# Moving VectorE's side work inside the period of a decoder-layer kernel

## The edit

VectorE's normalisation of the cross rows becomes a plain multiplication by the inverse sum; the identity is added later by GpSimd, to two 128x128 blocks for each sequence, after the transposes (the row sum used for the mean gets 1 added to it for that). In periods 4 to 11, 15, 20, 21 and 25 `between(p)` runs ahead of `invert_sums(p)` instead of behind it. The sums of the feed-forward weights go from period 18 to period 15, and GpSimd's add of the identity to these weights from period 17 to 13.

```diff
@@ VectorE, cross_normalise
                 for m in range(2):
-                    own = ident_pad[:, (1 - m) * P:(3 - m) * P]
-                    last = dve.scalar_tensor_tensor(energy[:, b, m, :], energy[:, b, m, :], xinv[:, b, m:m + 1],
-                                                    own, ALU.mult, ALU.add)
+                    last = dve.tensor_scalar(energy[:, b, m, :], energy[:, b, m, :], xinv[:, b, m:m + 1], None,
+                                             ALU.mult)
                 last.then_inc(energy_done, 1)
@@ VectorE, between and the loop over periods
+            READY = (4, 5, 6, 7, 8, 9, 10, 11, 15, 20, 21, 25)
+                if p == 15:
+                    sum_weights()
                 if p == 18:
-                    sum_weights()
                     add_attention(B0)
...
+                if p in READY:
+                    between(p)
                 invert_sums(p)
-                between(p)
+                if p not in READY:
+                    between(p)
@@ GpSimd, centre_mix and between
                 pool.wait_ge(mix_copied, b + 1)
-                pool.tensor_scalar(nmean[:, b, :], msum[:, b, :], -1.0 / DM, None, ALU.mult).then_inc(mix_mean, 1)
+                pool.tensor_scalar(nmean[:, b, :], msum[:, b, :], 1.0, -1.0 / DM, ALU.add,
+                                   ALU.mult).then_inc(mix_mean, 1)
+                for k in range(2):
+                    own = mix_T[:, b, k, k * P:(k + 1) * P]
+                    pool.tensor_tensor(own, own, ident, ALU.add).then_inc(mix_own, 1)
                 pool.wait_ge(mix_mean, b + 1)
+                pool.wait_ge(mix_own, 2 * b + 2)
...
-                if p == 17:
+                if p == 13:
                     add_own()
```

More of the change, by code:

```diff
@@ L208, in build @@
             sem(n) for n in ("xm_ready", "x2_summed", "x2T_ready", "x2T_copied"))
-        mix_mean, mix_centred = sem("mix_mean"), sem("mix_centred")
+        mix_mean, mix_own, mix_centred = sem("mix_mean"), sem("mix_own"), sem("mix_centred")
         own_added, ff_ready, ff_copied, lmax_done, lexp_done, gate_step, lora_done = (
```

## The program it belongs to

```
x = layernorm(x + attention(x, w_qkv, w_o))       # 16 heads of 128, rope, window of 64
query = ctx @ Wq.T + bq
key   = ctx @ Wk.T + bk
att   = softmax(query @ key.T, axis=-1)           # 256 x 256 in each sequence
x = layernorm(x + x @ att.T)                      # features mixed: x @ (I + att).T
x = layernorm(x + dense(x) + 16 * lora(x))        # top 2 of 8 experts weigh the lora
```

## The kernel as it stood

| what | value |
|---|---|
| time, median of 3 | 315.62 us (315.48 to 315.69) |
| the profiled execution's own time | 315.35 us |
| its span | 313.5 us |
| TensorE busy | 306.1 us, 98% of the span |
| VectorE busy | 244.7 us, 78% |
| ScalarE busy | 213.0 us, 68% |
| GpSimd busy | 165.2 us, 53% |
| share of TensorE in the chain that ended last | 95% |
| one cross maximum on VectorE | 656 ns |
| two weight sums on VectorE | 655 and 409 ns |
| one identity add of 128x128 on GpSimd | 466 ns |

### One profiled run, no edit

The page is one execution under the profiler, slowest core; times in us unless marked ns, Lnnn a source line. Parts: engine busy times, 40 slices in busy tenths (PEclk is TensorE's granted clock), DMA queues, the critical chain, the costliest instruction groups (busy, mean ns, idle before and its releaser), DMA issues.

```text
span 313.5 us, 6029 instructions
## 1 busy us (share of the span) xinstructions
PE 306.1 (98%) x1852; PEld 272.1 (87%) x1852; DVE 244.7 (78%) x836; ACT 213.0 (68%) x682; POOL 165.2 (53%) x161
## 2 busy tenths in 40 slices
PE   8999999999999999999999999999999999999992
PEld 6599989998888888898999988998999988998881
DVE  2867887888988888877778998878888888593583
ACT  3576777777678886676766557766765676769362
POOL 1865468676564655767675446436444351440132
PEclk9999999999999999999999999999999999999997
DMA  7472023142241212021111100111111000000002
GB/s 224 176 225 53 20 102 100 36 125 83 62 175 33 69 36 69 33 69 33 34 37 33 36 33 1 36 34 36 33 34 36 18 20 0 1 2 0 36 34 67
DMA packets 10095, 17.92 MB, mean 57 GB/s; under 512 B 1232, under 2 KB 2768, under 8 KB 9936
## 3 DMA queue, kind: packets, MB, share of 16 engines
q1 hardware_dynamic: 9632, 17.15, 17.3%
q10 hardware_dynamic: 432, 0.39, 0.4%
HBM read 16.49 MB, written 1.05 MB: 56 GB/s over the span
## 4 chain that ended last, share of the span: by engine, by line
PE 95%; DVE 2%; issue 1%; ACT 1%; POOLq 0%; POOL 0%; ACTq 0%
PE bank_y L318 15%; PE bank_q L318 13%; PE bank_v L318 13%; PE bank_k L318 13%; PE bank_o L445 7%; PE bank_s L415 6%; PE bank_s L413 4%; PE bank_o L447 4%; PE bank_o L430 2%; PE bank_o L431 2%; PE bank_v L519 1%; PE bank_v L551 1%; PE bank_v L334 1%; PE bank_v L489 1%; PE bank_q L343 1%
## 5 line engine op out<-in xcount | busy, mean ns | idle before, releaser
L999 ACT ACTIVATE probs<-masked,nmin 128x128 f32<-128x128 f32 x128 | 50.4, 395 | 62.5 <-DVE nmin L738 24.5
L1227 POOL TENSOR_TENSOR qk_lo<-stage,qk_hi 128x512 fp32r<-128x512 f32 x31 | 40.0, 1290 | 85.3 <-ACT qk_hi L963 85.3
L738 DVE CUSTOM_DVE_ANT_0 masked<-bank_s,mask 64x128 f32<-64x128 f32 (+1 forms) x192 | 50.3, 287 | 1.4
L1243 POOL TENSOR_TENSOR qr<-rope 128x512 f32<-128x512 f32 x32 | 41.3, 1292 | 4.6 <-DVE rope L727 4.6
L1243 POOL TENSOR_TENSOR kr<-rope 128x512 f32<-128x512 f32 x32 | 41.4, 1293 | 2.0 <-DVE rope L727 2.0
L1009 ACT ACTIVATE probs<-probs,rinv 128x128 f32<-128x128 f32 x128 | 40.8, 390 | 0.7 <-DVE rinv L759 0.2
L318 PE MATMUL bank_y<-o_hi,head_hi 128*128 128x256 f32 x128 | 36.5, 285 | 0.0
L318 PE MATMUL bank_y<-o_hi,head_lo 128*128 128x256 f32 x128 | 36.2, 283 | 0.0
L318 PE MATMUL bank_y<-o_lo,head_hi 128*128 128x256 f32 x128 | 36.1, 282 | 0.0
L415 PE MATMUL bank_s<-kr,qr 128*128 128x192 f32 x128 | 31.4, 327 | 0.0
L723 DVE TENSOR_TENSOR rope<-bank_q,cosT 128x512 f32<-128x512 f32 x32 | 22.1, 691 | 10.7 <-PE bank_q L318 7.9
(11 more groups left out here) (218 smaller groups left out, 872.2 us busy)
## 6 DMA issues: line engine op xcount, KB each, us to landing
stage<-w_qk_dram SPq DMA_DIRECT2D x31, 256.0 KB, 2.9
stage<-w_v_dram SPq DMA_DIRECT2D x8, 256.0 KB, 3.0
stage<-w_o_dram SPq DMA_DIRECT2D x8, 256.0 KB, 3.0
acc<-x_nat_dram SPq DMA_DIRECT2D x1, 1024.0 KB, 4.8
rope<-x_T_dram SPq DMA_DIRECT2D x2, 256.0 KB, 4.0
acc<-ctx_T_dram SPq DMA_DIRECT2D x2, 256.0 KB, 5.6
acc<-x_T_dram SPq DMA_DIRECT2D x1, 512.0 KB, 5.6
out_dram<-acc SPq DMA_DIRECT2D x2, 256.0 KB, 2.5
```

The source lines that it names most:

```text
L738: return dve.tensor_tensor_reduce(cols(masked[rows, b, o:o + S0]), scored, cols(mask[rows, o:o + S0]), -SCALE, 3e38, ALU.add, ALU.min, nmi ...
L999: last = act.activation(probs[:, u % 2, b, o], masked[:, b, o], ACT.Exp, bias=nmin[:, b, c:c + 1], scale=-1.0, accum_out=rsum[:, 2 * b + c ...
L1227: pool.tensor_tensor(qk_part(qk_lo, u), staged(u % 2), qk_part(qk_hi, u).bitcast(F32), ALU.subtract).then_inc(lo_done[u % 2], 1)
L1243: pool.tensor_tensor(dst[:, u % 2, :], rope[:, n, :], rope[:, n + 1, :], ALU.add).then_inc(rotated, 1)
```

## Timing with the edit

The edit saved 0.74% of the run time.

The kernel after takes 313.17 us (312.82 to 313.34, 6 executions) against 315.44 us for the kernel before on the same chip (315.25 to 315.69, 6 executions). The ratio is 0.9926, with a 95% interval from 0.9913 to 0.9938: 2.27 us or 0.7% faster. The profiled execution's span went from 313.5 to 311.3 us, 2.2 us less, so the two traces hold the whole difference.

A forecast was written before the change was run, and what follows sets the result against it. TensorE was taken to bound the kernel, but not in every period. Losses of 1.75 + 0.66 = 2.4 us could come back; 1.9 us was taken, giving 313.7 us, range 312.8 to 315.0 us.

The forecast's parts named there:

- Its mechanism: VectorE's side work pushes rope products, next head's low part and mask, ScalarE's exponentials and the copy TensorE's last product awaits.
- nine periods without a wait: Period 4 to 13: seven plain periods and two with transposes would take 74.8 us; about 1.75 us lost.
- their loss at 0.66 us: Periods 17 to 19: two plain and one with four transposes would take 25.1 us, but take 25.73 us.
- put them down to the hole: Weight sums, 1.06 us, leave period 18 for period 15, where the hole before the inverse sums takes them.
- the 2.4 us that could come back: Most that can return: 1.75 us from period 4 to 13 plus 0.66 us in periods 17 to 19.
- let 0.5 us stay: Part of 2.4 us stays, 1.9 us returns: period 19 keeps statistics and addition in place, ScalarE's own work is unchanged.
- the 0.93 us of identity adds in four periods: GpSimd gains these adds but idles in front of its weight splits, so little was expected from that.
- the way to end slower: Periods 10, 12, 14, 16: next even unit's scores wait for GpSimd's adds, 0.93 us four times; 316.9 us; slower: chance 0.04.
- the shorter normalisation: VectorE's hole before the inverse sums: normalisation moves there and is shortened; its two instructions take 0.53 us each.

## Afterwards

### Why the prediction was right

The prediction was 313.7 us, within 312.8 to 315.0 us; 313.17 us was measured. Its mechanism held: VectorE's side work delayed the next head's mask, with it ScalarE's exponentials and the copy that TensorE waits for, and the change puts that work where VectorE had been idle. In the kernel before, TensorE's product of values and probabilities began 0.14 to 0.15 us after that copy in each of the periods 6 to 12. One wait was not named: TensorE's transposes waited for VectorE's low part of a head itself, beginning 0.14 to 0.15 us after it in periods 8, 12, 19 and 20. With the order alone changed, the chain that ended last came over this wait (low part over at 185.83 us, transposes from 185.97 us).

**The main cause is the order.** VectorE idled 29.5 us in front of the inverse sums, in a hole of about 0.9 us in each period, waiting for ScalarE's exponentials; after the change 19.2 us are left. Of the 10.3 us that are gone, about 6.7 us are now filled by the cross maxima and the normalisation; the rest, in periods 15, 20, 21 and 25, bought no time. With nothing but this order put into the kernel before, the time fell from 315.31 to 313.72 us, and the stretch from period 4 to 13 from 76.52 to 74.72 us. With everything but this order it stayed at 76.13 us, and the whole kernel at 314.24 us; some of that loss, though, is an encounter of VectorE's normalisation with GpSimd's rope sums in period 11 (1.70 us for its two instructions), so the price of the old order is read from the first of these two kernels. TensorE's work sets the pace again in this stretch: nine periods without a wait were put at 74.8 us.

**The weight sums are the second cause, 0.70 us.** The prediction put their loss at 0.66 us. Periods 17 to 19 fell from 25.73 to 25.03 us when the sums left period 18. With the order alone, and the sums still in period 18, they kept 25.73 us; with the sums moved and the order undone they took 25.04 us. The hole is not what matters here: period 15 has no other side work, and there the sums cost nothing even behind the inverse. The prediction put them down to the hole; the move to a period with slack was enough.

**What was mis-sized is what stays lost.** Of the 2.4 us that could come back, the prediction let 0.5 us stay, because period 19 keeps its statistics and addition in the old place. Nothing stayed there: 25.03 us is no more than the 25.1 us of TensorE's work. What stayed was 0.28 us in period 12, which the prediction did not name. So 2.27 us came back in place of 1.9 us.

**GpSimd was misjudged.** The prediction expected little of the 0.93 us of identity adds in four periods, and as the way to end slower it named scores waiting for rope sums. No such wait appeared. What appeared is that VectorE's normalisation and GpSimd's rope sums hold each other up. With GpSimd idle the pair of instructions took 0.61 us (period 7); with the last 0.49 us of a rope sum beside its start 0.91 us (period 9); where the first of two rope sums began just as it did, 2.74 us (period 11). The centring in period 10, longer by the adds, pushes the rope sums onto that place. With the centring two periods later the sums ended 0.6 us before the pair, the pair took 0.61 us, and period 12 fell from 8.47 to 8.21 us.

The Trainium skill, "SBUF — State Buffer", section "Who interferes with whom", says that VectorE in a two-port mode, which this multiplication by a scalar can enter, and GpSimd exclude each other from a shared port pair for a whole instruction. The timings of period 11 agree: 2.74 us with two sums beside the pair, 0.61 us with none. The form with the identity has two input tensors. With the order alone, its pair took 2.12 us in period 11 against 0.88 us in period 7, and the second rope sum 1.48 us in place of 1.30 us. The same section of the Trainium skill says that a VectorE instruction with two inputs in SBUF contends with a GpSimd instruction that reads SBUF; these timings agree.

**The identity on GpSimd was worth something only without the order.** The prediction counted the shorter normalisation among the gains. With the side work behind the inverse it is shorter, 0.61 us in place of 0.88 us in period 7, and the stretch from period 4 to 13 was 0.39 us shorter than before, although the pair of period 11 became longer (1.70 us in place of 1.29 us). In the hole a shorter pair won nothing: with the identity left on VectorE every period of the stretch ran at TensorE's pace, 8.19 to 8.26 us, or 8.65 us with cross transposes. And the adds cost: with the identity left on VectorE the stretch took 74.72 us, with it on GpSimd 74.99 us. A kernel with the order, the moved sums and the identity on VectorE was not run; that it would be 0.27 us faster than the kernel after is only argued.

### What to carry to other kernels

An engine that works through a fixed list has holes where it waits for another engine in every turn; side work whose inputs are long there goes in front of that wait, and it is then free up to about the hole's length, here 0.9 us in each period. It buys time only where the delay had reached the engine that sets the pace: here in the cross periods, and not in periods 15, 20, 21 and 25. Before making such work shorter or handing it to another engine, try moving it: the order alone gave 1.59 us, and in the stretch from period 4 to 13 the hand-over gave nothing on top (74.99 us with it, 74.72 us without). Look at what the neighbour does in the hole too, since a 0.61 us pair became 2.74 us there, and at periods with slack, where 1.06 us of work cost nothing.

### What the runs showed of the hardware

GpSimd's sums and VectorE's pair took turns, one instruction each, as far as the times show, and VectorE did not get both of its instructions in between two sums: in period 11 of the kernel after its first instruction took 1.43 us and its second 1.39 us, each a little longer than the rope sum beside it (1.28 and 1.34 us), where the whole pair takes 0.61 us with GpSimd idle. Each of the two ended 0.15 us after one of the sums. With the identity still on VectorE the two instructions of period 11 ended 0.29 us after the sum beside them. The two engines met by timing alone: in period 7 of the same kernel the rope sums were over 0.25 us before the pair began. Of the 2.1 us that the pair lost in period 11, 0.28 us reached TensorE; the slack of the periods around took the rest.
